# A graph and mixture-of-experts kernel: weights loaded by tile, tokens kept in SBUF, weighted sum by matmul with diagonals

**Profile.** How to read it: one execution, slowest core, us unless ns; L and a number is a source line. 1 busy time by engine, 2 the same in 40 slices (tenths; PEclk the granted TensorE clock), 3 DMA queues, 4 the chain that set the end, 5 groups by cost and what they waited for, 6 DMA issues and landing times. The chain is left out here.

```text
span 1532.2 us, 31223 instructions
## 1 busy us (share of the span) xinstructions
PE 1286.3 (84%) x9256; PEld 1116.6 (73%) x9295; DVE 1119.8 (73%) x1940; ACT 882.0 (58%) x1935; POOL 248.9 (16%) x232
## 2 busy tenths in 40 slices
PE   4578888888799999999999999999574699999900
PEld 1466677667588888888888888888472699999900
DVE  8988899999676665666666566666557688989768
ACT  1678888888755555555556555555231566666512
POOL 1300000000000000000000000000170587888600
PEclk9899999999899999999999999999855799999955
DMA  5088888888876666666666666666140787344384
GB/s 183 33 205 198 196 201 207 200 197 206 211 233 204 186 184 182 176 182 185 184 185 181 171 187 184 187 183 179 54 163 6 205 268 237 106 107 105 90 284 145
DMA packets 225440, 267.35 MB, mean 174 GB/s; under 512 B 15763, under 2 KB 168066, under 8 KB 225298
## 3 DMA queue, kind: packets, MB, share of 16 engines
q1 hardware_dynamic: 211932, 240.41, 56.2%
q0 software_dynamic: 7680, 20.98, 4.6%
q10 hardware_dynamic: 5760, 5.25, 1.5%
HBM read 175.51 MB, written 91.07 MB: 174 GB/s over the span
## 5 line engine op out<-in xcount | busy, mean ns | idle before, releaser
L822 PE MATMUL ps_rows<-h_both,a_high 128*128 (+1 forms) x1875 | 507.1, 398 | 12.1 <-ACT halves L570 5.3
L662 DVE TENSOR_TENSOR a_low<-a_raw,a_high 128x640 fp32r<-128x640 f32 x375 | 305.6, 824 | 235.9 <-ACT a_high L556 232.9
L556 ACT ACTIVATE a_high<-a_raw 128x640 fp32r<-128x640 f32 x375 | 274.6, 740 | 289.1 <-PE ps_rows L825 267.4
L822 PEld LDWEIGHTS ps_rows<-h_both,a_high 128*128 128x128 f32 x1875 | 330.6, 191 | 70.6 <-ACT halves L570 14.4
L825 PEld LDWEIGHTS ps_rows<-h_both,a_low 128*128 128x128 f32 x1875 | 276.6, 191 | 33.0
L825 PE MATMUL ps_rows<-h_both,a_low 128*128 (+1 forms) x1875 | 285.2, 283 | 0.0
L799 PEld LDWEIGHTS ps_w<-lo_hot,key_w 128*128 128x128 bf16 x2736 | 196.7, 98 | 82.6 <-issue 81.3
L799 PE MATMUL ps_w<-lo_hot,key_w 128*128 128x160 bf16 x2736 | 212.0, 235 | 45.6 <-issue 40.8
L538 ACT ACTIVATE win<-ps_w 128x480 f32<-128x480 f32 x304 | 148.7, 575 | 58.6 <-PE ps_w L804 33.3
L646 DVE TENSOR_TENSOR key_w<-key_hot,tab_marks 128x1536 bf16<-128x1536 bf16 (+1 forms) x228 | 173.8, 817 | 0.0
L972 POOL MEMSET all_ones<- 128x800 f32 x1 | 0.8, 765 | 1051.4 <-POOLq L341 1051.4
(11 more groups left out here) (230 smaller groups left out, 1628.8 us busy)
## 6 DMA issues: line engine op xcount, KB each, us to landing
a_raw<-a_rows SPq DMA_DIRECT2D x375, 320.0 KB, 3.2
a_rows<-win SPq DMA_DIRECT2D x228, 240.0 KB, 3.6
w_raw<-in_L_ffn_w SPq DMA_DIRECT2D x32, 512.0 KB
a_rows<-win SPq DMA_DIRECT2D x76, 180.0 KB
b_t<-in_L_ffn_b ACTq DMA_DIRECT2D x40, 128.0 KB, 3.3
hf<-in_x SPq DMA_DIRECT2D x1, 3072.0 KB
x<-in_x SPq DMA_DIRECT2D x1, 3072.0 KB
tokens<-hf SPq DMA_DIRECT2D x4, 768.0 KB
```

The source lines that it names most:

```text
L556: a.activation(a_high[:, u, :], a_raw[:, u, :], ACT.Copy).then_inc(high_split, 1)
L662: v.tensor_tensor(a_low[:, u, :], a_raw[:, u, :], a_high[:, u, :].bitcast(F32), ALU.subtract).then_inc(low_split, 1)
L822: nc.tensor.matmul(ps[:, banks[w][r], :], a_high[:, u, r * P:(r + 1) * P], both, start=first, stop=False, skip_group_check=True)
```

**Timings so far.**

| | us |
|---|---|
| median of 3 runs | 1531.36 |
| lowest, highest | 1530.46, 1532.27 |
| profiled execution, its own time | 1533.89 |
| span of the profile | 1532.2 |
| PE busy | 1286.3 |
| DVE busy | 1119.8 |
| ACT busy | 882.0 |
| POOL busy | 248.9 |

**Computes.**

```python
x = x + gnn(_layernorm(x), edge_weight, src, dst)      # three sparse sums over 50000 edges
y = _layernorm(x)
gate_logits = y @ gate_w + gate_b
topk_vals, topk_idx = jax.lax.top_k(gate_logits, 2)
topk_w = jax.nn.softmax(topk_vals, axis=-1)
h = relu(einsum('bsh,ehf->bsef', y, w1) + b1)          # E=16, H=256, F=512
expert_out = einsum('bsef,efh->bseh', h, w2) + b2
sel = take_along_axis(expert_out, topk_idx[..., None], axis=2)
z = y + sum(topk_w[..., None] * sel, axis=2)
out = x + (z - mean(z)) / sqrt(var(z) + 1e-5) * gamma + beta
```

**Modification.**

- `w_raw` holds two tiles' weights instead of 16 experts'. SyncE reads each tile's expert number and loads its w1 and w2, 512 KB each, once per tile; b2 is loaded by SyncE too, no longer from ScalarE's queue.
- x1 and y stay in SBUF; x1 is not stored, and the last stage loads neither.
- Experts and last stage are in one block, with no barrier between them. The last stage waits for the semaphores of the scatters.
- ScalarE writes 50 diagonals of 128x128, which hold the weights of the nodes. The sum y + weighted results is three plain fp32 matmuls per chunk into one of eight PSUM banks; statistics and normalisation read PSUM. 44 bf16 matmuls on zeros are run ahead of it.

```diff
 phase_route
-            full, tail = rows_of(x1_dram, s)
-            sp.wait_ge(beta_added, s.FULL)
-            sp.dma_start(full, x1[:, 0:s.FULL, :]).then_inc(y_stored, 16)
...
 phase_experts
-        w_raw = [sb(f"w{n}_raw", [P, s.E, WN]) for n in (1, 2)]
+    w_raw = [sb(f"w{n}_raw", [P, 2, WN]) for n in (1, 2)]
...
-            load(0)
-            with sp.Fori(1, s.E) as e:
-                sp.wait_ge(w_loaded, e * 32)
-                load(e)
-            sp.wait_ge(w_loaded, s.E * 32)
+        def expert(t):
+            return bass.DynSlice(sp.value_load(routes.expert[0:1, one(t)], min_val=0, max_val=s.E - 1), 1)
+
+        def load(n, t, u, e):
+            dram = (w1, w2)[n]
+            if late(t, 2):
+                sp.wait_ge(w_low_ready[n], t - 1)
+            sp.dma_start(w_raw[n][:, u, :].rearrange("p (k f) -> p k f", f=dram.shape[2]),
+                         dram[e, :, :].rearrange("a (k p) f -> p (a k) f", p=P)).then_inc(w_loaded[n][u], 16)
+
+        def load_b2(t, u, e):
+            if late(t, 2):
+                sp.wait_ge(y_ready, (t - 1) * HALVES)
+            sp.dma_start(b2_t[:, u, :], b2[e, :].broadcast_to([P, D])).then_inc(b2_loaded[u], 16)
+
+        def run(t, u):
+            if there(t):
+                e = expert(t)
+                load(0, t, u, e)
+                load(1, t, u, e)
+            if there(t - 1):
+                load_b2(t - 1, 1 - u, expert(t - 1))
...
 phase_combine
+    @block.tensor
+    def _(pe):
+        pe.wait_ge(y_ready, s.MT * (s.TB // P))
+        for _ in range(44):
+            nc.tensor.matmul(ps_z[:, NBANK - 1, :], none[:, 0:P], none[:, :], start=True, stop=True)
+        for g in range(NG):
+            for k in range(2):
+                pe.wait_ge(found_in[g][k], 16 + 16 * (g == NG - 1))
+            for c in GROUPS[g]:
+                n = rows(c)
+                pe.wait_ge(diag_ready, 2 * (c + 1))
+                if c >= NBANK:
+                    pe.wait_ge(normalised, c - NBANK + 1)
+                nc.tensor.matmul(ps_z[0:n, c % NBANK, 0:D], ident[0:n, 0:n], y[0:n, c, :], start=True, stop=False)
+                nc.tensor.matmul(ps_z[0:n, c % NBANK, 0:D], diag[0:n, 0, c, 0:n], found[0:n, c, 0, :],
+                                 start=False, stop=False)
+                nc.tensor.matmul(ps_z[0:n, c % NBANK, 0:D], diag[0:n, 1, c, 0:n], found[0:n, c, 1, :],
+                                 start=False, stop=True).then_inc(mixed, 1)
...
+        for c in range(CH):
+            for k in range(2):
+                nc.scalar.activation(diag[:, k, c, :], ident[:, :], ACT.Copy,
+                                     scale=routes.weight[:, k, c:c + 1]).then_inc(diag_ready, 1)
...
-                        v.scalar_tensor_tensor(y[0:n, c, :], found[0:n, c, k, :], routes.weight[0:n, k, c:c + 1],
-                                               y[0:n, c, :], ALU.mult, ALU.add).then_inc(mixed, 1)
...
+                v.bn_stats(stats[0:rows(c), c, :], ps_z[0:rows(c), c % NBANK, 0:D]).then_inc(stats_ready, 1)
```

More of the change, by code:

```diff
@@ L838, in _, with phase_route @@
                         step(layer, w, CH - RING + u, u, False, u == RING - 1)
-def phase_route(nc, s, moments, x1, y, gate_w, gate_b, b1, beta, routes, y_dram, x1_dram):
+def phase_route(nc, s, moments, x1, y, gate_w, gate_b, b1, beta, routes, y_dram):
     with ExitStack() as ctx:
@@ L919, in phase_route @@
         link_dve = sem("link_y")
-        beta_added = sem("beta_added")
         y_stored = sem("y_stored")
@@ L959, in _ @@
             sp.dma_start(tail, y[0:s.REST, s.FULL, :]).then_inc(y_stored, 16)
-            full, tail = rows_of(x1_dram, s)
-            sp.wait_ge(beta_added, s.FULL)
-            sp.dma_start(full, x1[:, 0:s.FULL, :]).then_inc(y_stored, 16)
-            sp.wait_ge(beta_added, CH)
-            sp.dma_start(tail, x1[0:s.REST, s.FULL, :]).then_inc(y_stored, 16)
-            sp.wait_ge(y_stored, 16 * 7)
+            sp.wait_ge(y_stored, 16 * 5)
         @block.gpsimd
@@ L991, in _ @@
                 pool.wait_ge((y_odd if c % 2 else y_even), c // 2 + 1)
-                g.tensor_tensor(x1[:, c, :], x1[:, c, :], bt[:], ALU.add).then_inc(beta_added, 1)
+                g.tensor_tensor(x1[:, c, :], x1[:, c, :], bt[:], ALU.add)
         @block.scalar
@@ new lines, in phase_experts, with sb, sem, late @@
+def phase_experts(nc, s, ctx, early, block, routes, w1, w2, b2, y_dram, moe_dram):
+    def sb(name, shape, dt=F32):
+        return early.enter_context(nc.sbuf_tensor(name, shape, dt))
+    def sem(name):
+        return ctx.enter_context(nc.semaphore(name))
+    D, F, MT, TB = s.D, s.F, s.MT, s.TB
+    KD, KF, HALVES = D // P, F // P, TB // P
+    WN = KD * F
+    ident = ctx.enter_context(nc.sbuf_tensor("ident_e", [P, P], F32))
+    none = ctx.enter_context(nc.sbuf_tensor("none_e", [P, 512], BF16))
+    diag = ctx.enter_context(nc.sbuf_tensor("diag", [P, 2, s.CH, P], F32))
+    w_high = [sb(f"w{n}_high", [P, 2, WN], F32R) for n in (1, 2)]
+    w_low = [sb(f"w{n}_low", [P, 2, WN], F32R) for n in (1, 2)]
+    b2_t = sb("b2_t", [P, 2, D])
+    x_t = sb("x_t", [P, 2, HALVES, D])
+    x_high = sb("x_high", [P, 2, KD, TB], F32R)
+    x_low = sb("x_low", [P, 2, KD, TB], F32R)
+    b1_t = sb("b1_t", [P, 2, KF])
+    hid = sb("hid", [P, 2, KF, TB])
+    hid_high = sb("hid_high", [P, 2, KF, TB], F32R)
+    hid_low = sb("hid_low", [P, 2, KF, TB], F32R)
+    y_t = sb("y_t", [P, 2, HALVES, D])
+    ones = sb("ones_e", [P, P])
+    w_raw = [sb(f"w{n}_raw", [P, 2, WN]) for n in (1, 2)]
+    ps_x = early.enter_context(nc.psum_tensor("ps_x", [P, 2, KD, TB], F32))
+    ps_h = early.enter_context(nc.psum_tensor("ps_h", [P, 2, KF, TB], F32))
+    ps_o = early.enter_context(nc.psum_tensor("ps_o", [P, 2, HALVES, D], F32))
+    x_loaded = [sem(f"tokens_in_{u}") for u in range(2)]
+    y_stored = [sem(f"results_out_{u}") for u in range(2)]
+    w_loaded = [[sem(f"w{n}_in_{u}") for u in range(2)] for n in (1, 2)]
+    b2_loaded = [sem(f"b2_in_{u}") for u in range(2)]
+    tabs = sem("ident_ready")
+    w_high_ready = [sem(f"w{n}_high_ready") for n in (1, 2)]
+    w_low_ready = [sem(f"w{n}_low_ready") for n in (1, 2)]
+    x_turned = sem("x_turned")
+    x_high_ready = sem("x_high_ready")
+    x_low_ready = sem("x_low_ready")
+    first_done = sem("first_done")
+    b1_ready = sem("b1_t_ready")
+    hid_ready = sem("hid_ready")
+    hid_high_ready = sem("hid_high_ready")
+    hid_low_ready = sem("hid_low_ready")
+    second_done = sem("second_done")
+    y_ready = sem("y_ready")
+    def late(t, first):
+        return not isinstance(t, int) or t >= first
+    def one(t):
+        return slice(t, t + 1) if isinstance(t, int) else bass.DynSlice(t, 1)
+    def rows(t):
+        return slice(t * TB, (t + 1) * TB) if isinstance(t, int) else bass.DynSlice(t * TB, TB)
+    def nth(t, u):
+        return (t - u) * 8 + 16
+    def iterations(eng, last, run):
+        for t in range(4):
+            run(t, t % 2)
+        pairs = (last + 1 - 4) // 2
+        with eng.Fori(0, pairs) as j:
+            run(j * 2 + 4, 0)
+            run(j * 2 + 5, 1)
+        for t in range(4 + 2 * pairs, last + 1):
+            run(t, t % 2)
+    def there(t):
+        return not isinstance(t, int) or 0 <= t < MT
+    @block.sync
+    def _(sp):
+        def expert(t):
[17 more added lines that the diff above has]
+                load_b2(t - 1, 1 - u, expert(t - 1))
+        iterations(sp, MT - 1, run)
+        run(MT, MT % 2)
+    @block.gpsimd
+    def _(pool):
+        g = nc.gpsimd
+        g.memset(ones[:], 1.0).then_inc(tabs, 1)
+        g.memset(none[:], 0.0).then_inc(tabs, 1)
+        pool.wait_ge(tabs, 2)
+        g.affine_select(out=ident[:], in_=ones[:], pattern=[[1, P]], compare_op=ALU.is_equal,
+                        fill=0.0, base=0, channel_multiplier=-1).then_inc(tabs, 1)
+        def gather(t):
+            if t >= 2:
+                pool.wait_ge(x_turned, t - 1)
+            for h in range(HALVES):
+                g.indirect_dma_start(
+                    out=x_t[:, t % 2, h, :], out_offset=None, in_=y_dram,
+                    in_offset=bass.IndirectOffsetOnAxis(
+                        ap=routes.token[:, t * HALVES + h:t * HALVES + h + 1], axis=0),
+                ).then_inc(x_loaded[t % 2], 16)
+        def scatter(t):
+            pool.wait_ge(y_ready, (t + 1) * HALVES)
+            for h in range(HALVES):
+                g.indirect_dma_start(
+                    out=moe_dram, out_offset=bass.IndirectOffsetOnAxis(
+                        ap=routes.row[:, t * HALVES + h:t * HALVES + h + 1], axis=0),
+                    in_=y_t[:, t % 2, h, :], in_offset=None,
+                ).then_inc(y_stored[t % 2], 16)
+        for t in range(MT + 4):
+            if t < MT:
+                gather(t)
+            if t >= 4:
+                scatter(t - 4)
+        for u in range(2):
+            pool.wait_ge(y_stored[u], 16 * HALVES * (MT // 2))
+    @block.scalar
+    def _(act):
+        a = nc.scalar
```

(260 more changed lines are left out.)

365 lines of the change are left out of this document (removed).

**Effect.** New time over old: 1.0048, so close to no change.

| | us |
|---|---|
| before, median of 30 runs | 1531.59 (1526.87 to 1536.51) |
| after, median of 30 runs | 1538.67 (1528.23 to 1546.42) |
| ratio after/before, 95% interval | 1.0048 [1.0035, 1.0061] |
| profiled execution after, own time and span | 1534.0, 1532.2 |

What follows compares the result with a forecast made beforehand. TensorE was taken to bound the expert stage and VectorE the last stage: 1531.4 - 20 (sums) - 2.5 (earlier start) + 2 (latency) + 4 (experts) + about 3 (waits) = 1518 us, 8 times in 10 between 1505 and 1537.

Steps and rivals of the forecast that it cites:

- the last stage 17.5 us shorter: Last stage: 20 us of sums off VectorE, 2.5 us earlier start, against 2 us latency and about 3 us of waits.
- about +4 us, if the double buffer hides the landings: Expert stage: the loss of 1 us in 40 under weight loads lasts the whole stage instead of its first half.
- 281 GB/s: Expert stage: 172 GB/s of weights loaded per tile on top of the 109 GB/s that the tiles move anyway.
- 20 us of sums leaving VectorE: Last stage: all 50 weighted sums, 4.04 us per ten, go from VectorE to TensorE; VectorE keeps 39 us.
- the earlier start: Last stage: 6.4 MB loaded instead of 12.8, no barrier before it, first results asked for at once: about 2.5 us earlier.
- VectorE's waits for TensorE's sums: Last stage: about 3 us added for waits between TensorE, its eight banks and VectorE.
- 18 to 35 us: Last stage: 150 instructions at 0.117 us take 18 us, or 35 if each goes over its columns twice; under VectorE's 39.
- The rival that was named: Last stage: TensorE at the lower clock after waiting for scatters, sums 70 us, kernel near 1547 us; slower given 0.16.
- the sum of the terms: Whole kernel: 1531.4 - 20 - 2.5 + 2 + 4 + about 3 = 1518 us.

**Why the prediction was wrong.**

The prediction was 1518 us: the last stage 17.5 us shorter, the experts 4 us longer than in the kernel before (1531.4). The measured median is 1538.67, outside its range and on the other side. Two steps failed: the expert stage became 15.5 us longer instead of 4, and the last stage 10.5 us shorter instead of 17.5.

**The main cause: a small load that waits holds back the weights behind it.** The step that failed is the condition in "about +4 us, if the double buffer hides the landings". It was stated and not checked against the order in which SyncE issues. SyncE works through its loads in order: the w1 of a tile is issued behind a b2 load (the bias of the second product, 128 KB) that first waits for VectorE's results of an earlier tile. At the tile looked at, the buffer for w1 was free at 1294.36 us and w1 was issued at 1298.83, 4.5 us later. That left a lead of 3.7 us for a load that took a median of 5.8 us to land. In the whole stage ScalarE waited 47.6 us in 30 pieces for raw weights, and the experts took 282.6 us instead of 267.1, +15.5 instead of +4. With nothing changed but the place of the b2 load, one tile later in SyncE's order, w1 had a lead of about 8 us, ScalarE's waits for weights fell to one of 5.2 us, the experts took 272.1 us and the kernel 1523.6. With b2 on ScalarE's queue it was 268.6 and 1521.9 us. In the kernel before, loading by tile in this order alone took the kernel from 1530.7 to 1550.3 us.

"Initiating DMAs on multiple engines concurrently will only save the time on the sequencer it takes to initiate the DMA", says the Trainium skill (DMA: Bandwidth & Descriptors, Issuing engines are not separate DMA queues). The runs agree as far as bandwidth goes: a second queue was not needed, since 1523.6 us on the one and 1521.9 us on two are within 2 us. What a second queue gave here was freedom from another load's wait.

**The price of the traffic itself was forecast about right.** Expected were 281 GB/s and about +4 us. With the order mended, the stage moved 266 to 268 GB/s at a DMA share of 0.81 to 0.86 and took 1.5 to 5 us more than before. With the order as it was and each weight load cut to a quarter it took 265.5 us. So the late issue alone cost nothing and the bytes alone 1.5 to 5 us; together they cost 15.5: a 512 KB load, which took 5.8 us to land, comes too late, and a 128 KB load, which took 2.8 us, does not. Each of these stage times is from one profile. A second profile of the same expert code in the late order gave 290.5 us instead of 282.6, so the 15.5 us are known only roughly. But both, and the 287.6 us of the kernel before with this loading, lie more than 10 us above every profile in which w1 was early or small (265.5 to 272.1).

**What stays open.** TensorE's recorded waits are for gathered tokens, 23.9 us against 13.2 before, not for weights; they fell to 16.6 us when b2 moved. Two ways lead there, and no run separates them. Late weights delay ScalarE, VectorE and the results, so GpSimd's scatter waits (33.0 us, against 20.0 before and 20.7 with b2 one tile later) and the next gather is issued behind it. Or w1 and w2, 1 MB issued within 1 us (1298.83 for 1.00 us), delay the gathers that are under way; in the mended order the same two issues were spread over 3.5 to 4 us. Some of the loss is clock: after a wait of 2.4 us for tokens TensorE was granted 0.50 from 1344 to 1347 us and its matmuls came 0.21 us apart instead of 0.12, while the kernel before was granted 1.00 from 1210 to 1440.

**The last stage: -10.5 us instead of -17.5.** The two terms that were meant to bring it, 20 us of sums leaving VectorE and the earlier start, came: the first sum began 7.0 us behind the last scatter's issue (1474.6) instead of 12.0 (1469.1). Missing from the forecast was a new wait, put at nothing: gamma, the scale of the last normalisation, stood first in the queue before the change, which moved it behind 6.4 MB of results. It was issued at 1484.9 us, landed at 1492.6, and VectorE stood idle for 7.6 us. The changed kernel has the line in its new place, and the forecast passed over it. With gamma behind the first group's results the last part fell from 64.6 to 57.8 us, 17.3 us below the kernel before, next to the forecast of 17.5. Two misses nearly cancel in that: the start came 5.0 us earlier instead of 2.5, and VectorE's waits for TensorE's sums behind the first came to 5.2 us instead of 3. The kernel took 1532.4 us then, ratio 1.0015 [0.9998, 1.0032], since the experts were still slow.

**The price of the sums on TensorE lay within its bounds, near the upper one.** Forecast were 18 to 35 us for the 75 plain fp32 matmuls that form the weighted sums; they take 0.43 us each, 32 us. True fp32 takes "4 passes through PE array", says the Trainium skill (FP8 and Floating Point Precision, TensorE Precision Notes); the trace agrees, with 0.43 us against 0.117 us for the fp32r matmuls of the same 256 columns, 3.7 times.

**The rival that was named did not happen.** TensorE was to fall to the lower clock ahead of the sums and take 70 us for them. The 44 matmuls on zeros kept it busy from 1465.4 to 1474.8 us, and the first sums ran at a granted clock of 1.00. It dipped later: after 5.6 us idle, while VectorE waited for gamma, the granted clock was 0.50 and seven matmuls took 6.0 us instead of 3.0. The real way to a slower kernel, late weights, was not among those weighed.

With the b2 load one tile later, gamma behind the first group and 22 instead of 44 matmuls on zeros the kernel took 1516.2 us, ratio 0.9903 [0.9868, 0.9938], next to the forecast of 1518. Its experts took 3.8 us more and its last part 17.6 us less than in the kernel before, against the forecast 4 and 17.5. That bears out the sum of the terms, not the forecast for the kernel as it stood.

**What to carry to other kernels.**

Where one engine issues all loads, write down for each load what it waits for and which loads stand behind it: one small load that waits for a late result shortens the lead of every load behind it, and the two buffers of this kernel did not help against that. Issue first what has long been free, and a load that must wait one step later or elsewhere. A small constant that the first group of a stage needs belongs ahead of the bulk; in a diff, look at every load that changed its place, and not only at those that are new or gone.

**What the runs showed of the hardware.**

- Heavy DMA traffic next to gathers and scatters cost TensorE little when the weights were issued early: 268 GB/s at a share of 0.81 with TensorE 98% busy (226.15 of 230 us), against 253 GB/s at 0.83 and 95% busy (218.05) in the changed kernel.
- The load of gamma, 128 KB, behind 6.4 MB on the same queue landed 7.7 us after its issue began, where in the kernel before, as the first load of its queue, it took 4.2.
- TensorE's clock: with 44 matmuls on zeros running right up to the sums, the granted clock was 1.00 (2.4 GHz) and the first pair of instructions took 0.59 us; with 22, and 2.6 us of waiting for results ahead of the sums, the first three pairs took 1.19, 1.06 and 1.06. It was back at full pace at 1464.04. In the expert stage the changed kernel fell to 0.50 (1.2 GHz) after a wait of 2.4 us (stretch, length, busy time of TensorE, its weight loads, VectorE, ScalarE and GpSimd, granted clock, DMA share, GB/s):

```profile
1344.00:1347.00 3.00, 2.73 (x13) 2.73 (x14) 3.00 (x4) 1.66 (x3) 2.39 (x3) 0.50 0.90 254
```

- The changed kernel's time spread more than that of the kernel before: 1528.2 to 1546.4 us in 30 runs against 1526.9 to 1536.5. No run shows why.
